# Banded 3x3 depthwise convolution: blocks that end with each image, halves divided by block of the image

**Profiler page.** One profiled execution on the slowest core, in us unless ns is written; L12 is line 12 of the kernel. 1 busy time (PEld: TensorE's weight loads), 2 busy tenths in 40 slices (PEclk: granted clock), 3 DMA queues, 4 the chain that ended last, 5 costly groups with the idle time before them and its releaser, 6 DMA issues.

```text
span 800.1 us, 9165 instructions
## 1 busy us (share of the span) xinstructions
PE 603.5 (75%) x3584; PEld 338.8 (42%) x3584; DVE 778.9 (97%) x548; ACT 676.3 (85%) x641; POOL 0.2 (0%) x4
## 2 busy tenths in 40 slices
PE   3875777777777777777777777777777777777776
PEld 1443444444444444444444444444444444444433
DVE  8899999999999999999999999999999999999992
ACT  3885988888888888888888888888888888888876
POOL 0000000000000000000000000000000000000000
PEclk9998999999999999999999999999999999999999
DMA  9898999999999999999999999999999999999956
GB/s 371 345 380 354 353 398 413 408 423 425 421 422 421 425 421 421 419 422 421 422 421 423 420 419 422 414 418 419 421 413 417 416 419 419 416 417 402 407 211 250
DMA packets 37158, 320.97 MB, mean 401 GB/s; under 512 B 4204, under 2 KB 4348, under 8 KB 4348
## 3 DMA queue, kind: packets, MB, share of 16 engines
q1 hardware_dynamic: 36948, 320.34, 97.5%
q10 hardware_dynamic: 168, 0.06, 0.0%
HBM read 160.34 MB, written 160.04 MB: 400 GB/s over the span
## 4 chain that ended last, share of the span: by engine, by line
DVE 86%; issue 9%; PE 2%; ACT 1%; DMA 1%; ACTq 0%
DVE xb L218 41%; DVE xb L203 22%; DVE hi L211 21%; PE sums L271 2%; DVE lo L225 1%; PE band_ps L254 1%; ACT bands L146 1%; DMA ones<-ones_rows 1%; DVE wd L195 0%; ACT lo L130 0%; ACT ob L139 0%; ACTq L152 0%; DVE wg L181 0%; DVE wa L187 0%; DVE wg L182 0%
## 5 line engine op out<-in xcount | busy, mean ns | idle before, releaser
L271 PE MATMUL sums<-hi,bands 128*128 128x407 f16 x1536 | 392.7, 337 | 176.2 <-DVE hi L211 172.2
L139 ACT ACTIVATE ob<-sums 128x814 f32<-128x814 f32 x384 | 325.4, 851 | 100.6 <-PE sums L271 100.6
L271 PE MATMUL sums<-lo,bands 128*128 128x407 f16 x1536 | 392.8, 337 | 0.0
L218 DVE SCALAR_TENSOR_TENSOR xb<-hi,xb 128x2444 f32<-128x2444 f16 x128 | 344.9, 2695 | 0.0
L130 ACT ACTIVATE lo<-xb 128x2444 f16<-128x2444 f32 x128 | 287.1, 2243 | 5.1 <-DVE xb L218 5.1
L271 PEld LDWEIGHTS sums<-hi,bands 128*128 128x128 f16 x1536 | 141.8, 97 | 301.2 <-DVE hi L211 197.3
L271 PEld LDWEIGHTS sums<-lo,bands 128*128 128x128 f16 x1536 | 150.1, 98 | 118.2 <-issue 1.9
L203 DVE TENSOR_SCALAR xb<-xb 128x2444 f32<-128x2444 f32 x128 | 182.3, 1424 | 0.2 <-DMA xb<-x_rows 0.2
L211 DVE TENSOR_SCALAR hi<-xb 128x2444 f16<-128x2444 f32 x128 | 182.3, 1424 | 0.0
L146 ACT ACTIVATE bands<-band_ps 128x768 f16<-128x768 f32 x128 | 103.3, 807 | 11.3 <-PE band_ps L254 11.3
L225 DVE TENSOR_SCALAR lo<-lo 128x2444 f16<-128x2444 f16 x128 | 101.0, 789 | 6.6 <-ACT lo L130 6.6
(11 more groups left out here) (7 smaller groups left out, 1.9 us busy)
## 6 DMA issues: line engine op xcount, KB each, us to landing
xb<-x_rows SPq DMA_DIRECT2D x128, 1222.0 KB, 14.8
out_rows<-ob SPq DMA_DIRECT2D x128, 1221.0 KB, 12.3
w<-w_rows SPq DMA_DIRECT2D x1, 108.0 KB
ones<-ones_rows ACTq DMA_DIRECT2D x1, 54.0 KB
spread<-spread_rows ACTq DMA_DIRECT2D x1, 2.2 KB
```

The lines of the kernel that those rows point to most:

```text
L139: nc.scalar.activation(ob[:, t % OB, c * OUT_BLOCKS:(c + 1) * OUT_BLOCKS].rearrange("p (h n) -> p h n", h=2), sums[:, (t * CH + c) % PS, : ...
L218: nc.vector.scalar_tensor_tensor(x, hi[:, t % HB, :], -TO_HALF_GRID, x, ALU.add, ALU.subtract).then_inc(rest_ready, 1)
L271: last = nc.tensor.matmul(sums[:, channel % PS, n, 0:HALF], band, parts[k][:, first:first + HALF], start=(side == 0 and k == 0), stop=(sid ...
```

**Old kernel.**

| what | before |
|---|---|
| median of 3 runs | 801.82 us |
| profiled execution: own time, span in its trace | 801.87 us, 800.1 us |
| VectorE busy | 778.9 us (97%), 548 instructions |
| ScalarE busy | 676.3 us (85%), 641 |
| TensorE busy: products, weight loads | 603.5 us (75%) x3584, 338.8 us (42%) x3584 |
| granted TensorE clock, mean | 0.995 of full speed |
| chain that ended last | VectorE 86%, "issue" 9%, TensorE 2%, ScalarE 1%, DMA 1% |
| data queue | 320.34 MB, 97.5% of 16 engines' span; 417 to 425 GB/s in most middle slices |
| VectorE waiting for a load | 0.2 us, once |
| ScalarE L139 (sums, 814 elements a partition) | x384, mean 851 ns; 100.6 us idle before them, ended by TensorE |
| a load: from issue to landing, median | 14.8 us |

**Task.**

```
x: (32, 384, 56, 56) float32, weight: (384, 1, 3, 3) float32
xq = floor(x * 2**16) / 2**16, clipped to [-2**15, 2**15 - 1]
wq = sign(w) * 2**clip(round(log2|w|), -14, 0)
out = conv(xq, wq, stride 1, padding 1, groups=384)      # depthwise, float32
```

**Change tried.** An image has 25 whole blocks (3200 places), a channel 800 instead of 814. The halves of a channel are blocks 0 to 11 and 12 to 24 of every image, so their columns are taken in runs of 12 or 13 out of 25. At an image's last block (first band) and first block (second band) only 64 of the 128 rows of the product belong to the image; these blocks get products of their own, 32 columns with 64 rows, four a channel. TensorE works through a tile by half (three channels each), into three banks a half; two evictions a tile instead of three. ScalarE's order becomes low part, second half of the tile before the last, bands, first half of the last tile. The helper for shifts on ScalarE is never used here: `EVERY, AT = 1000, 999` and there are 128 tiles.

```diff
-HALF = -(-B * (H + 1) * ROW // (2 * P))
-OUT_BLOCKS = 2 * HALF
-IMAGE = OUT_BLOCKS * P // B
+BLOCKS = -(-H * ROW // P)
+IMAGE = BLOCKS * P
+OUT_BLOCKS = B * BLOCKS
+SPLIT = 0, BLOCKS // 2, BLOCKS
...
-        sums = ctx.enter_context(nc.psum_tensor("sums", [P, PS, 2, 512], fp32))
+        sums = ctx.enter_context(nc.psum_tensor("sums", [P, 2, CH, 512], fp32))
...
-                sp.wait_ge(evicted, (t + 1) * CH)
+                sp.wait_ge(evicted, (t + 1) * 2)
...
-                for c in range(CH):
-                    act.wait_ge(sums_ready, t * CH + c + 1)
-                    nc.scalar.activation(
-                        ob[:, t % OB, c * OUT_BLOCKS:(c + 1) * OUT_BLOCKS].rearrange("p (h n) -> p h n", h=2),
-                        sums[:, (t * CH + c) % PS, :, 0:HALF], ACT.Copy).then_inc(evicted, 1)
+                act.wait_ge(sums_ready, t * 2 + h + 1)
+                some = slice(SPLIT[h], SPLIT[h + 1])
+                wide = SPLIT[h + 1] - SPLIT[h]
+                nc.scalar.activation(
+                    ob[:, t % OB, :].rearrange("p (c b k) -> p c b k", c=CH, k=BLOCKS)[:, :, :, some],
+                    sums[:, h, :, 0:B * wide].rearrange("p c (b k) -> p c b k", k=wide),
+                    ACT.Copy).then_inc(evicted, 1)
...
-                if t >= LAG:
-                    evict(t - LAG)
-                if t // STEP + 1 < GROUPS:
-                    evict_bands(t // STEP + 1, t % STEP)
-            for t in range(TILES - LAG, TILES):
-                evict(t)
...
+                if t > 1:
+                    evict(t - 2, 1)
+                if t > 0:
+                    if t - 1 + STEP < TILES:
+                        evict_bands((t - 1) // STEP + 1, (t - 1) % STEP)
+                    evict(t - 1, 0)
+            evict(TILES - 2, 1)
+            evict(TILES - 1, 0)
+            evict(TILES - 1, 1)
...
-                for side in range(2):
-                    band = bands[:, t // STEP % 2, t % STEP * CH + c, side * P:(side + 1) * P]
-                    for k in range(2):
-                        for n in range(2):
-                            first = c * OUT_BLOCKS + n * HALF + (1 - side)
-                            last = nc.tensor.matmul(sums[:, channel % PS, n, 0:HALF], band,
-                                                    parts[k][:, first:first + HALF],
-                                                    start=(side == 0 and k == 0), stop=(side == 1 and k == 1))
+                wide = SPLIT[h + 1] - SPLIT[h]
+                for c in range(CH):
+                    total = sums[:, h, c, 0:B * wide].rearrange("p (b k) -> p b k", k=wide)
+                    for side in range(2):
+                        band = bands[:, t // STEP % 2, t % STEP * CH + c, side * P:(side + 1) * P]
+                        first = c * OUT_BLOCKS + 1 - side
+                        at_edge = h == 1 - side
+                        edge = wide - 1 if side == 0 else 0
+                        inner = slice(0, wide - 1) if side == 0 else slice(1, wide)
+                        own = slice(0, LEAD) if side == 0 else slice(LEAD, P)
+                        some = inner if at_edge else slice(0, wide)
+                        images = [part[:, first:first + OUT_BLOCKS].rearrange("p (b k) -> p b k", k=BLOCKS)
+                                  [:, :, SPLIT[h]:SPLIT[h + 1]] for part in parts]
+                        for k in range(2):
+                            last = nc.tensor.matmul(total[:, :, some], band, images[k][:, :, some],
+                                                    start=(side == 0 and k == 0), stop=(side == 1 and k == 1 and not at_edge))
+                        for k in range(2 if at_edge else 0):
+                            last = nc.tensor.matmul(total[:, :, edge], band[own, :], images[k][own, :, edge],
+                                                    start=False, stop=(side == 1 and k == 1))
```

More of the change, by code:

```diff
@@ L11 @@
 assert ROW + 1 <= LEAD
-HALF = -(-B * (H + 1) * ROW // (2 * P))
-OUT_BLOCKS = 2 * HALF
-IMAGE = OUT_BLOCKS * P // B
-assert IMAGE >= (H + 1) * ROW and IMAGE * B == OUT_BLOCKS * P and HALF <= 512
+BLOCKS = -(-H * ROW // P)
+IMAGE = BLOCKS * P
+OUT_BLOCKS = B * BLOCKS
+SPLIT = 0, BLOCKS // 2, BLOCKS
+assert B * (BLOCKS - BLOCKS // 2) <= 512
 CH = 3
@@ L32 @@
 XB, HB, LB, OB = 8, 4, 4, 4
-PS = 3
 MOVE = 1
-LAG = 1
+EVERY, AT = 1000, 999
 assert TILES % MOVE == 0 and MOVE < XB and MOVE < OB and JOIN * GROUP <= 512 // (PRODUCTS // 2)
@@ L85, in conv_kernel @@
         x_shifted = sem("x_shifted")
+        act_shifted = sem("act_shifted")
         hi_ready = sem("hi_ready")
@@ L95, in conv_kernel, with act_shifts, on_act_upto @@
         block = ctx.enter_context(nc.Block())
+        def act_shifts(t):
+            return t % EVERY == AT
+        def on_act_upto(t):
+            return len(range(AT, t + 1, EVERY))
         @block.sync
@@ L123, in _, with shift @@
         def _(act):
+            def shift(t):
+                x = xb[:, t % XB, :]
+                act.wait_ge(x_in[t % XB], (t // XB + 1) * 16)
+                nc.scalar.activation(x, x, ACT.Copy, scale=UNIT, bias=-QUARTER).then_inc(act_shifted, 1)
             def low_part(t):
@@ L127, in low_part, with evict @@
                 if t >= LB:
-                    act.wait_ge(sums_ready, (t + 1 - LB) * CH)
+                    act.wait_ge(sums_ready, (t + 1 - LB) * 2)
                 nc.scalar.activation(lo[:, t % LB, :], xb[:, t % XB, :], ACT.Copy,
                                      scale=-BELOW_ONE, bias=-TO_HALF_GRID).then_inc(lo_made, 1)
-            def evict(t):
-                if t >= OB:
+            def evict(t, h):
+                if h == 0 and t >= OB:
                     act.wait_ge(stored[t % OB], t // OB * 16)
-                for c in range(CH):
-                    act.wait_ge(sums_ready, t * CH + c + 1)
-                    nc.scalar.activation(
-                        ob[:, t % OB, c * OUT_BLOCKS:(c + 1) * OUT_BLOCKS].rearrange("p (h n) -> p h n", h=2),
-                        sums[:, (t * CH + c) % PS, :, 0:HALF], ACT.Copy).then_inc(evicted, 1)
+                act.wait_ge(sums_ready, t * 2 + h + 1)
[5 more added lines that the diff above has]
+                    ACT.Copy).then_inc(evicted, 1)
             def evict_bands(group, i):
@@ L157, in _ @@
                 low_part(t)
-                if t >= LAG:
-                    evict(t - LAG)
-                if t // STEP + 1 < GROUPS:
-                    evict_bands(t // STEP + 1, t % STEP)
-            for t in range(TILES - LAG, TILES):
-                evict(t)
+                if t + 2 < TILES and act_shifts(t + 2):
+                    shift(t + 2)
+                if t > 1:
[7 more added lines that the diff above has]
+            evict(TILES - 1, 1)
         @block.vector
@@ L205, in high_part @@
             def high_part(t):
-                dve.wait_ge(x_shifted, t + 1)
+                if act_shifts(t):
+                    dve.wait_ge(act_shifted, on_act_upto(t))
+                else:
+                    dve.wait_ge(x_shifted, t + 1 - on_act_upto(t))
                 if t >= HB:
-                    dve.wait_ge(sums_ready, (t + 1 - HB) * CH)
+                    dve.wait_ge(sums_ready, (t + 1 - HB) * 2)
                 nc.vector.tensor_scalar(hi[:, t % HB, :], xb[:, t % XB, :], -HI_LIMIT, HI_LIMIT, ALU.max,
@@ L232, in _ @@
             for t in range(TILES):
-                if t + 1 < TILES:
+                if t + 1 < TILES and not act_shifts(t + 1):
                     shift(t + 1)
@@ L257, in build_bands, with convolve @@
                 last.then_inc(band_sums, 1)
[L259 to L264, removed]
+            def convolve(t, h):
+                if t > 0:
+                    pe.wait_ge(evicted, (t - 1) * 2 + h + 1)
                 parts = hi[:, t % HB, :], lo[:, t % LB, :]
-                for side in range(2):
-                    band = bands[:, t // STEP % 2, t % STEP * CH + c, side * P:(side + 1) * P]
-                    for k in range(2):
-                        for n in range(2):
-                            first = c * OUT_BLOCKS + n * HALF + (1 - side)
-                            last = nc.tensor.matmul(sums[:, channel % PS, n, 0:HALF], band,
-                                                    parts[k][:, first:first + HALF],
-                                                    start=(side == 0 and k == 0), stop=(side == 1 and k == 1))
+                wide = SPLIT[h + 1] - SPLIT[h]
[17 more added lines that the diff above has]
+                                                    start=False, stop=(side == 1 and k == 1))
@@ L291, in _ @@
                 pe.wait_ge(lo_ready, t + 1)
-                for c in range(CH):
-                    convolve(t, c)
+                for h in range(2):
+                    convolve(t, h)
 def kernel(x, L0_conv_weight):
```

**Predicted.** The prediction took VectorE to bound the kernel, with TensorE, ScalarE and the data queue keeping within its period. It summed 801.8 - 12.5 (shorter passes) + 2.5 (longer end) = 791.8 us and predicted 791.5 us, range 788 to 802.

**After the run.** Change in run time: +12.1%.

The changed kernel takes 898.93 us (median of 4 runs, 898.16 to 899.94) against 801.81 us: a ratio of 1.121, with a 95% interval of 1.119 to 1.123. That is 97 us slower, and outside the forecast range.

The account below looks back on a forecast made before the run.

Parts of the forecast that it names:

- VectorE sets the period and gets 0.098 us a tile shorter: VectorE, mid-run: four passes shrink from 2444 to 2402 elements, about 0.098 us a tile, 12.5 us over 128 tiles.
- TensorE needs about 5.4 us a tile: TensorE, each tile: long, edge and band products together take about 5.4 us, within the new period of 5.91 us.
- 12 edge products at about 0.08 us each, 1 us a tile: TensorE, image edges: short streams no longer hide weight loads, so 12 edge products add about 0.08 us each.
- 24 long products at 0.43 ns a column, 4.0 us: TensorE, each tile: 24 long products have 9,600 columns less 384, at one column per 0.43 ns, about 4.0 us.
- ScalarE and the data queue hold the period: ScalarE evicts 2400 elements instead of 2442, in two pieces; the data queue, 97.5% occupied, keeps up as loads and stores shrink.
- The end gets longer by 2.5 us: After VectorE's last pass: TensorE's backlog of nearly three tiles and a longer last eviction give back 2.5 us.
- The strongest way to slower: TensorE: 64-row edge products cost 0.174 us like long ones, 6.45 us a tile, about 860 us; slower had 0.13.

**Why the prediction was wrong.**

The kernel became slower, 898.9 us instead of 801.8, because TensorE became the bound. The largest part of its added work is the change between products of 128 and of 64 rows: the edge products, those of 64 rows at an image's first and last block, stand six times a tile as a pair between long products of 128 rows. With the edge products on all 128 rows, everything else kept, the kernel took 793.5 us instead of 898.9.

**VectorE sets the period and gets 0.098 us a tile shorter: right as far as VectorE goes.** With the edge products left out the period was 5.906 us against 6.004 before, 0.098 us less, and the kernel took 791.8 us, the sum that was forecast. That the whole sum came out there is partly luck: it held 2.5 us for a longer end, reckoned with edge products that this kernel does not have and with long products faster than they were. In the changed kernel the gain is out of reach: VectorE waits 87.3 us in all for buffers that TensorE frees late, and a tile takes 6.77 us.

**TensorE needs about 5.4 us a tile: wrong, it needs 6.77.** This step decided the result, and two of its terms were too small.

The larger miss is "12 edge products at about 0.08 us each, 1 us a tile". They cost 0.15 us each (0.30 us a pair), 1.8 us a tile. The forecast's reason was short streams that no longer hide their weight loads. That is not where the time went: with 128 rows a pair cost 0.10 us, 0.6 us a tile, less than forecast, and its first weight load still ran under the long product ahead. Left out was what happens at a change of rows: in the changed kernel the weight load of the first 64-row product starts 0.29 us after the start of the long product before it, 0.06 us before that product's recorded end, while between products of 128 rows the next load starts within about 0.01 us of the product before it. The way back costs about as much again. That is 0.20 us a pair, 1.2 us a tile. Putting the six edge products of half a tile one after another, so that the change is made twice a tile in each direction instead of six times, brought the kernel to 805.1 us with the same products. Why the load comes late no run shows. The Trainium skill, page "TensorEngine Tiling (Array Packing)", section Key Properties, says that changing the tiling mode drains TensorE. If products of 128 and of 64 rows are two such modes, which no run here shows, the trace agrees, with a load that comes 0.29 us into a product recorded as 0.35 us long.

The second term is "24 long products at 0.43 ns a column, 4.0 us". In the changed kernel a column took about 0.506 ns, as the columns are read in runs of 11 to 13 and half of the long products write their sums in such runs. Reading neighbouring columns alone brought 898.9 down to 857.4 us, writing the sums side by side as well to 819.3 us; a tile then took 6.11 instead of 6.77 us, so the runs cost 0.66 us a tile. Either of the two is enough to slow a product: 384 columns took 0.17 us without both, 0.19 us with runs on the reading or on the writing side, and still 0.19 to 0.20 with both. The Trainium skill, page "Advanced Engine Details and Errata", section PSUM Cachelines, says that any access pattern of PSUM that is not contiguous slows matmuls; the trace agrees, with 0.19 instead of 0.17 us. The same page of the Trainium skill, section SBUF Cachelines, gives a penalty when each access falls into another line; here reading runs of 12 fp16 columns took 0.19 instead of 0.17 us, and which part of a run pays is not told apart by these runs.

Together: 5.906 us is VectorE's period. TensorE's 6.77 us is 0.86 us above it, and 128 tiles x 0.86 = 110 us; the changed kernel is 107 us slower than the one without edge products. Without the changes of rows TensorE needs 6.77 - 1.2 = 5.6 us and fits; without the runs it needs 6.11 us and does not. So the changes of rows are enough by themselves to make TensorE the bound; the runs are not: with the runs and with edge products of 128 rows the kernel took 793.5 us.

**ScalarE and the data queue hold the period: right.** Two evictions cost 1.19 + 1.27 us where three cost 3 x 0.85 us. With the edge products on 128 rows and a tile of 5.91 us, ScalarE still waited 105.8 us in all for TensorE's sums, about 0.8 us a tile, and VectorE waited 0.3 us in all for a load. In the changed kernel ScalarE idles 1.45 us a tile, waiting for TensorE.

**The end gets longer by 2.5 us: right in kind, too small for the changed kernel.** From the end of VectorE's last pass to the end of the span it went from 10.5 to 18.2 us, 7.7 us more, as TensorE's tiles are longer there than reckoned; without the edge products it is 13.9 us, 3.4 more. This is small beside the 110 us.

**The strongest way to slower, edge products as dear as long ones, with TensorE as the bound at 6.45 us a tile and about 860 us, came nearest.** Its price for an edge product, 0.174 us, was somewhat above the measured 0.15, but the nearness is luck: the price is not the product's own (0.05 us on 128 rows) but that of the changes of rows. The missing 40 us are, roughly, the 0.66 us a tile of the runs, less what the edges cost under that price. It was given 0.13, as TensorE was said to have 0.5 us to spare; that spare rested on a price for products of 64 rows, which no row of the trace showed.

**What to carry to other kernels.**

A product with fewer rows is not a cheaper product: a change between 128 and 64 rows cost about 0.2 us here for the way in and out. Put products with the same number of rows in one sequence, or fill the rows up to 128. The run with 128 rows also added the neighbour image's part; weights of zero in the other 64 rows would leave that out, and no run here had them. A saving of 1.7% on the bounding engine is safe only if the next engine's new work is priced by trace rows of its own kind; here TensorE idled 1.35 us a tile, and its work grew from about 4.5 us (24 x 0.174 + 0.33) to 6.77, by 2.3 us, of which 1.2 are the changes of rows. Price a product's columns by whether they are read and written without gaps: reading and writing both without gaps gave back 0.66 us a tile.

**What the runs showed of the hardware.**

- A TensorE product's weight load runs under the product before it if both have 128 rows: with the edge products on 128 rows, a load began at 452.70 us together with the product that began at 452.70. The load of a 72-row band product does so too (459.56, with the 128-row product of 459.55, in the changed kernel). Between 128 and 64 rows it starts 0.29 us after a product of 384 columns began. Among 64-row products on the same rows it again starts with the product before it (456.42, with the product of 456.41, where the edge products of a half stand together).
- Short products of 32 columns with their own weight loads follow one another after 0.04 to 0.06 us when they stand together on 64 rows, and after 0.04 us on 128.
- Reading runs of 11 to 13 columns in fp16, or writing sums with a gap after every 11 or 12 fp32 places, cost 0.06 to 0.08 ns a column (0.49 to 0.51 against 0.426); the two do not add up.
- ScalarE's evictions took about the same time an element with runs of 12 or 13 floats as before: 1152 elements in 1.19 us and 1248 in 1.27 us, 1.02 to 1.03 ns an element, against 0.85 us for 814 in two stretches of 407 (1.04 ns). What part of each is fixed, these lengths do not tell apart.
